# Two-slot loads for weight quantization, a later place for half of it, and an output store issued one step later

### What does this kernel compute?

```python
xn = layernorm(x)
q, k, v = xn @ wq.T + bq, xn @ wk.T + bk, xn @ wv.T + bv     # rope on q and k
s = causal_softmax(q @ k.T / 8) @ v @ wo.T + bo              # per head, heads joined
def quantize(w):
    gamma = mean(abs(w))
    return clip(round(w / (gamma + 1e-8)), -1, 1)
hidden = sigmoid(xn @ quantize(w1).T) * (xn @ quantize(w2).T)
g = silu(hidden @ quantize(w3).T)
out = x + s * g
```

### Which lines change?

It has three parts. The loads of the quantization jobs are issued up to two jobs ahead, each into the one of the two `dch` buffers that its job reads. The groups behind the projection sections have 10 jobs and not 20, and the call that issued all remaining ones at the end of the stage is gone; during attention, every 30 tasks, 4 quantization jobs are issued as long as any is left, then 4 repack jobs, then 7 jobs of w3, and behind attention all that is left of each kind, in that order. In the last stage the store of an output tile is issued behind the `s` load of the next tile.

```diff
     def emit_quant_some(k):
-        nonlocal qj_i, t_q2c_free, t_q2a_free
+        nonlocal qj_i, ql_i, t_q2c_free, t_q2a_free
         for _ in range(k):
             if qj_i >= len(quant_jobs):
                 return
+            while ql_i < min(qj_i + 2, len(quant_jobs)):
+                mi_, src_, dst_ = quant_jobs[ql_i]
+                db_ = ql_i % 2
+                t_dch_load[db_] = P.dma("sw", dch[db_][:, 0:QW], src_,
+                                        waits=[t_dch_free[db_]])
+                ql_i += 1
             mi, src, dst = quant_jobs[qj_i]
             db = qj_i % 2
-            tl = P.dma("sw", dch[db][:, 0:QW], src, waits=[t_dch_free[db]])
+            tl = t_dch_load[db]
...
             else:
-                emit_quant_some(20)
-    emit_quant_some(10 ** 9)
+                emit_quant_some(10)
...
         job_tick += 1
-        if job_tick % 42 == 0:
-            emit_repack_some(4)
-            if rp_i >= len(repack_jobs):
-                emit_w3_some(9)
+        if job_tick % 30 == 0:
+            if qj_i < len(quant_jobs):
+                emit_quant_some(4)
+            elif rp_i < len(repack_jobs):
+                emit_repack_some(4)
+            else:
+                emit_w3_some(7)
+    emit_quant_some(10 ** 9)
     emit_repack_some(10 ** 9)
     emit_w3_some(10 ** 9)
...
+    pend_ost = [None]
...
                         t_sl = P.dma("sw", sob[xb_][:, :],
...
+                        if pend_ost[0] is not None:
+                            po_, pou, pxb = pend_ost[0]
+                            t_od = P.dma("sw", po_, oub[pxb][:, :], waits=[pou])
+                            t_oub_free[pxb] = t_od
+                            pend_ost[0] = None
...
-                        t_od = P.dma("sw", out_t.ap()[lo:lo + 128,
-                                                      ob * 256:(ob + 1) * 256],
-                                     oub[xb_][:, :], waits=[t_ou])
-                        t_oub_free[xb_] = t_od
+                        pend_ost[0] = (out_t.ap()[lo:lo + 128,
+                                                  ob * 256:(ob + 1) * 256],
+                                       t_ou, xb_)
...
+    if pend_ost[0] is not None:
+        po_, pou, pxb = pend_ost[0]
+        t_od = P.dma("sw", po_, oub[pxb][:, :], waits=[pou])
+        t_oub_free[pxb] = t_od
+        pend_ost[0] = None
```

More of the change, by code:

```diff
@@ L402, in build_nc @@
     qj_i = 0
+    ql_i = 0
     t_dch_free = [None, None]
+    t_dch_load = [None, None]
     t_q2c_free = None
```

### What did one profiled run look like?

The page is one execution under the profiler, slowest core; times in us unless marked ns, Lnnn a source line. Parts: engine busy times, 40 slices in busy tenths (PEclk is TensorE's granted clock), DMA queues, the critical chain, the costliest instruction groups (busy, mean ns, idle before and its releaser), DMA issues.

```text
span 9015.7 us, 51610 instructions; the slowest of 8 cores (8920.9 to 9015.7 us)
## 1 busy us (share of the span) xinstructions
PE 4246.5 (47%) x15503; PEld 1493.8 (17%) x15760; DVE 2569.1 (28%) x3595; ACT 1376.1 (15%) x1656; POOL 843.4 (9%) x1364
## 2 busy tenths in 40 slices
PE   0011135222112222667644444440289995699955
PEld 0000012110001111111100000000134442244422
DVE  0244544333322222444433333330011211122111
ACT  0000001111110000333322223230001100011000
POOL 0000024222220000000000000000000001100011
PEclk9755567666556666555555555555699997899978
DMA  9655543323333222544421111114422223222232
GB/s 110 139 174 171 171 133 88 78 74 88 86 88 79 72 66 65 118 112 106 101 69 48 53 48 48 48 47 123 106 84 82 75 79 98 73 78 80 75 97 71
DMA packets 734801, 811.40 MB, mean 90 GB/s; under 512 B 504256, under 2 KB 574272, under 8 KB 731456
## 3 DMA queue, kind: packets, MB, share of 16 engines
q1 hardware_dynamic: 633152, 438.91, 18.5%
q0 software_dynamic: 92160, 360.79, 15.6%
q10 hardware_dynamic: 9216, 8.39, 0.3%
HBM read 533.23 MB, written 222.30 MB: 84 GB/s over the span
## 4 chain that ended last, share of the span: by engine, by line
PE 35%; DMA 28%; DVE 17%; issue 7%; ACT 5%; SPq 4%; POOL 2%; another core or an unknown queue 1%; DVEq 1%; ACTq 0%; POOLq 0%
DMA dch<-w 9%; PE p L953 7%; PE p L964 7%; PE psc L784 6%; DMA gch<-w 6%; PE psS L744 5%; DVE rcs L790 5%; PE p L1014 4%; DMA w3ch<-w 3%; DMA sob<-s_sc 3%; SPq L97 3%; PE pqkv L475 3%; PE ps L862 3%; DVE q2c L424 2%; ACT q2a L416 2%
## 5 line engine op out<-in xcount | busy, mean ns | idle before, releaser
L752 ACT ACTIVATE expb<-psS,negm 128x1024 bf16<-128x1024 f32 x640 | 711.8, 1114 | 1182.5 <-PE psS L744 1182.5
L784 PE MATMUL psc<-expb,VBUF 128*65 128x512 bf16 x1280 | 675.8, 631 | 419.1 <-DVE expb L762 162.2
L475 PE MATMUL pqkv<-wXT,XNT 128*128 128x512 bf16 x3006 | 739.6, 403 | 224.9 <-DMA wXT<-wq_bf 195.5
L1014 PE MATMUL p<-w3b,HIDT 128*128 128x512 bf16 x2760 | 623.8, 387 | 308.3 <-DMA w3b<-w3qT 305.4
L480 PE MATMUL pqkv<-bias_sl,ones_r 1*128 1x512 bf16 x192 | 75.5, 393 | 1417.0 <-DMA bias_sl<-bk 719.9
L953 PE MATMUL p<-XNT,w12b 128*128 128x512 bf16 x2760 | 636.7, 381 | 83.3 <-DMA w12b<-w1qT 40.5
L744 PE MATMUL psS<-qtb,ktb 64*128 64x512 bf16 x1280 | 659.3, 617 | 12.8 <-DMA ktb<-k_sc 12.8
L964 PE MATMUL p<-XNT,w12b 128*128 128x512 bf16 x2759 | 632.2, 379 | 6.3 <-DMA w12b<-w2qT 3.4
L790 DVE RECIPROCAL rcs<-psc 1x512 bf16<-1x512 f32 x128 | 429.4, 3355 | 274.1 <-PE psc L784 273.1
L320 PE MATMUL pstr<-id_sb,xcb 128*128 128x128 bf16 x256 | 29.8, 309 | 990.0 <-DVE xcb L307 990.0
L416 ACT ACTIVATE q2a<-dch,nthv 128x1024 bf16<-128x1024 f32 x176 | 202.1, 1148 | 1576.5 <-DMA dch<-w 1576.5
(11 more groups left out here) (107 smaller groups left out, 3008.0 us busy)
## 6 DMA issues: line engine op xcount, KB each, us to landing
gch<-w SPq DMA_DIRECT2D x256, 512.0 KB, 4.4
dch<-w POOLq DMA_DIRECT2D x176, 512.0 KB, 4.8
w3ch<-w POOLq DMA_DIRECT2D x64, 704.0 KB, 5.5
w3b<-w3qT SPq DMA_DIRECT2D x16, 2816.0 KB, 15.9
w1q<-q2c POOLq DMA_DIRECT2D x88, 256.0 KB, 2.4
w2q<-q2c POOLq DMA_DIRECT2D x88, 256.0 KB, 2.4
w1qT<-rpb POOLq DMA_DIRECT2D x16, 1408.0 KB, 8.1
w2qT<-rpb POOLq DMA_DIRECT2D x16, 1408.0 KB, 8.2
```

The source lines that it names most:

```text
L475: P.emit("pe", (lambda pp, dtt, ltt, wbb: lambda e: e.matmul(pp[:, :], XNT[:, dtt * L + ltt * 128:dtt * L + ltt * 128 + 128], wXT[wbb][:, ...
L752: t_exp = P.emit("act", (lambda ps_, ex_, gl, nn: lambda e: e.activation(ex_[:, 0:gl * 512], ps_[:, 0:gl * 512], AF.Exp, bias=negm[:, nn:n ...
L784: t_cm = P.emit("pe", (lambda vs, ex_, jj, st, sp: lambda e: e.matmul(psc[:, :], vs, ex_[:, jj * 512:(jj + 1) * 512], start=st, stop=sp))( ...
L1014: lambda e: e.matmul(pp[:, l4 * 512:(l4 + 1) * 512], HIDT[:, ht_ * 1024 + ltl_ * 128: ht_ * 1024 + ltl_ * 128 + 128], w3b[hh][:, hl * 512: ...
```

### How fast was the old version?

| | before |
|---|---|
| timed runs (2) | 9024.83 and 9228.78 us, median 9126.81 us |
| the profiled execution's own time | 9017.21 us |
| its span, slowest core | 9015.7 us (all cores 8920.9 to 9015.7) |
| TensorE busy | 4246.5 us, 47% |
| VectorE busy | 2569.1 us, 28% |
| ScalarE busy | 1376.1 us, 15% |
| GpSimd busy | 843.4 us, 9% |
| chain that ended last, by engine | PE 35%, DMA 28%, DVE 17% |
| largest single item of that chain | DMA dch<-w, 9% |

### Did it help?

The kernel now needs 2.3% less time.

The changed kernel takes 0.9765 of the time before (95% interval 0.9696 to 0.9833); its lowest time is 8804.12 us, that of before 8985.47 us. The profiled execution spans 8808.4 us, against 9015.7 before: 207 us less. 417 less were forecast.

A forecast was written before the change was run, and what follows sets the result against it. Quantization was taken to bound the kernel in the projections. From 9017 us: -1190 (projections), -345 (attention), +1210 (exposed tail), -95 (last stage), about 8600 us, range 8430 to 8830; faster by over 2% 0.85, within 2% 0.10, slower 0.05.

The forecast's parts named there:

- the exposed stretch: Between attention and the barrier: 32 repacks, 570 us, and 64 w3 jobs, 640 us, now stand serially, adding 1210 us.
- The feared case: Prefetch hides nothing, jobs stay at 9.1 us: projections save only 820 us, attention about nothing, about 9310 us; slower given 0.05.
- the projections, 1190 forecast: Projections: 10 jobs at 4.7 us take about 47 us; eight sections save 136 us each, the last about 100.
- attention, 345 forecast: Attention: w3 jobs leaving save about 545 us, 21 quantization groups cost 275, faster tasks save about 75; 345 us saved.
- the last stage, 95 forecast: Last stage: one tile of lookahead halves the unhidden 5.25 us per output tile, about 12 us in each of 8 blocks.

### Why the change was worth half of what was forecast

**The main cause.** The kernel became 2.35% faster because loading the quantization's weights ahead, and issuing the output store one step later, save far more time than the move of half the quantization into attention gives away. With all 176 jobs back in the projections and the old slots in attention, the other two parts kept, the kernel took 8310 us, 706 less than the 9016 before: 554 of it in the projections, which loading ahead shortens, and 141 in the last stage, where the four kernels with the later store took 2100 to 2118 us and the two without it 2246 and 2253. With the move alone, put into the kernel before, it took 9457.5, 442 more: the projections and attention were 755 us shorter, the stretch behind attention 1189 longer. All three parts together give 8808. The move loses time because quantization then takes every slot between attention tasks: 9 groups of 10 in the projections and 21 slots of 4 make 174 of the 176 jobs. No slot is left for the 32 repack jobs and the 108 w3 jobs. They run behind attention with TensorE idle, 1553 us where it was 373. When only the order of the slots was turned round, w3 first, that stretch fell to 882 us and the span to 8430 (8514 on the slowest core), though attention grew by 299 us.

**What was right.** The direction, the mechanism of the parts in the main, and the exposed stretch: it was forecast to grow by 1210 us, from 16.3 us and some issue for a repack job and 9.95 for a w3 job, and it grew by 1180 (15.8 and 10.0 measured). The feared case, in which loading ahead hides nothing and a job stays at 9.1 us, didn't come: by the starts of the compare on VectorE, the mean interval of two jobs in a group fell from 8.8 to 5.7 us. The measured 8808 us lie inside the stated 8430 to 8830, near the upper end.

**What failed: the projections, 1190 forecast, 1019 measured.** The forecast took a job at 4.7 us, so 47 for a group of 10, against 183 for the group of 20 read from the first section: 136 us saved in each of eight sections. By the starts of the compare on VectorE, the mean period of a section was 240.5 us before ((3468.07 - 1543.97)/8) and 121.4 with the change ((2527.26 - 1555.79)/8): 119 us saved and not 136. That is about 135 of the 171 us missing. Of the 17 us in each section some 7 come from the group of 20, at 8.8 us a job and not 9.1, and 10 from the group of 10, at 5.7 and not 4.7. The rest lies in the last section, which saved 78 us and not 100, and in a first job that came 12 us later.

The job was mis-sized because a chain through the one result buffer was undercounted: 0.86 us from the compare's start to the combine's, 1.23 of combining, 0.55 until GpSimd issues the store, and 2.4 until it has landed and the next compare may write, 5.04 in all. Jobs of a group in the changed kernel's timeline (start us, us, engine, line, operation, [idle before, what ended it]) show it in steady state, 1969.16 - 1964.11 = 5.05 us apart, with VectorE idle for 2.96 before each:

```profile
1925.78 23.32 SPq L97 DMA_TRANSPOSE wXT<-wv_bf  x16
...
1942.18 0.75 DVE L427 TENSOR_SCALAR q2c<-dch,nthv 128x1024 bf16<-128x1024 f32 x1 [8.64 <-DMA w1q<-q2c]
...
1964.11 0.75 DVE L427 TENSOR_SCALAR q2c<-dch,nthv 128x1024 bf16<-128x1024 f32 x1 [2.96 <-DMA w1q<-q2c]
...
1969.16 0.75 DVE L427 TENSOR_SCALAR q2c<-dch,nthv 128x1024 bf16<-128x1024 f32 x1 [2.96 <-DMA w1q<-q2c]
```

The first store of that group, beside the 16 transposed loads of a later section's weights, held the compare up for 8.64 us. Such slow first jobs take the mean of a group from 5.1 to 5.7. With a second result buffer the waits for the store vanished from the profile, a group of 10 fell from 52 to about 45 us, and projections and attention together became 151 us shorter; so the store's landing was the limit, and the loads came next.

The Trainium skill, "DMA: Bandwidth & Descriptors", section "Anatomy of one DMA — SWDGE (gpsimd) path", says that most of a DMA's fixed cost of about 2 us is the wait until the last byte is confirmed to have landed. The trace shows the whole alone: the 256 KB store takes a median of 2.3 to 2.4 us from issue to landing, and it is this landing that the next compare waits for; how much of it is the confirmation no run here shows.

The forecast's reason why the projections stand still, that ScalarE and VectorE serve the jobs in order, left out a third stream. In eight sections TensorE's wait ended with the load of the section's bias, which GpSimd issues behind the last store of the group. These waits are the stall itself, 1417 us before and 468 with the change (engine and line, waited for: us in total, times, longest; the first two lines are before, the others after):

```profile
PE pqkv L480 <- DMA bias_sl<-bk: 719.9, 4, 187.0
PE pqkv L480 <- DMA bias_sl<-bv: 697.1, 4, 180.1
...
PE pqkv L488 <- DMA bias_sl<-bk: 250.0, 4, 68.8
PE pqkv L488 <- DMA bias_sl<-bv: 218.3, 4, 60.4
```

Whether a bias load issued ahead of the group would shorten them is not shown: no run moved it, and ScalarE and VectorE would still be busy with the jobs.

**What failed: attention, 345 forecast, 239 measured.** The forecast was 545 us for the w3 groups that leave, less 275 for 21 slots of quantization at 13 us, and 75 more since tasks were said to take 3.0 us beside repacking and 2.8 otherwise. Two of these steps failed. The 2.8 us were false: between two w3 groups of the kernel before, with no repacking, TensorE worked from 4711.85 to 4836.96 (its next wait of 80.34 us ended at 4917.30) on 42 tasks, 2.98 us each, so there were no 75 us to be had. And a slot of four jobs costs (2247 - 642 x 3.0)/21 = 15.3 us, not 13, another 46. The w3 groups were worth 560 us and not 545, 15 the other way.

**What failed the other way: the last stage, 95 forecast, 129 measured.** The forecast was that one tile of lookahead halves the wait for the load of `s` behind the store, 12 us in each block of 512 output columns. In the chain of the kernel before, the loads of `w3b` that open a block stand at 7386.35, 7512.64 and 7637.19, 126.3 and 124.6 us apart; with the store one step later they stand 107.3 and 109.7 apart (start us, us, what; the first two lines are before, the others after):

```profile
7386.35 12.73 DMA w3b<-w3qT
...
7512.64 13.08 DMA w3b<-w3qT
...
7310.27 12.71 DMA w3b<-w3qT
...
7417.53 14.92 DMA w3b<-w3qT
...
7527.26 16.17 DMA w3b<-w3qT
```

Over eight blocks it is 129/8 = 16 us each. Between the first two of these loads the chain before went through 14 output tiles, 5.4 us apart; after, it goes through three, and the rest is hidden by matmuls. So the wait was not halved but mostly taken off the chain.

**Why small misses made a large one.** The forecast was the difference of 1630 us saved and 1210 lost. The savings came out 171 and 106 us short in two stages, and 30 and 34 us came back in the other two, which is luck, since the terms have nothing to do with each other: 213 us in all, 13% of the savings but half of the net of 420.

### What carries over to other kernels?

When background jobs move into slots of a later stage, count the slots and name the jobs that they push out; here one order of the same slots against another was worth 378 us (8808 against 8430), and leaving the jobs where they were another 120 (8310). A load issued ahead moves the wait to the next single buffer in the job, so follow the job round through its store before pricing it. Where a forecast is a difference of two large sums, read each period over all its repeats and not from the first.

### What did the runs show that was not expected?

The parts add up almost: -706 for loading ahead with the late store, +442 for the move, -264 in sum, against -207 measured together. The stage lengths place most of the remaining 57 us: alone, the move makes projections and attention 755 us shorter (728 and 27), beside the two-slot loads 703 (465 and 238), so it has less to hide once a job is shorter. Two executions of the kernel before, 8985 and 9049 us, differ by as much, so nothing more rests on the 57.

At the start of most groups the first store of 256 KB landed late while the 16 transposed loads for a later section were under way: in the group shown above the compare waited 8.64 us for the first store and 2.96 to 4.43 for the later ones. The last two groups of the projections have no such loads beside them, and there the first two compares already stand 5.1 us apart, against 5.8 to 10.7 in the seven groups before. No run moved the transposed loads, so that they are the cause is not shown.

TensorE's granted clock was 0.50 throughout attention in all six kernels, its lower level of 1.2 GHz, though TensorE computed for 1330 us of 2168 in the shortest and 1331 of 2546 in the longest. Fewer waits in that stage did not raise it. In the output projection behind the idle stretch it was 0.93 or 0.94, and 0.84 in one execution, where the stage took 318 us and not 290; no run explains that one.
